# Attention with the mask added by VectorE, layers with two homes for weights, and a reordered first pass of the finishing stage

### Which function is being tuned?

```python
def _L0_attn_ref(x, w_q, w_kv, w_o, k_weights):       # 16 heads of 64
    q = x @ w_q * (1.0 / jnp.sqrt(jnp.asarray(d, x.dtype)))
    q = q.reshape(b, L, h, v).transpose(0, 2, 1, 3)
    kv = (x @ w_kv).reshape(b, L, h, v).transpose(0, 2, 1, 3)
    k = kv * (1.0 + k_weights)
    logits = jnp.einsum('bhik,bhjk->bhij', q, k)
    logits = jnp.where(mask, logits, jnp.asarray(-1000000.0, logits.dtype))   # mask: lower triangle
    a = jax.nn.softmax(logits, axis=-1)
    y = jnp.einsum('bhij,bhjv->bhiv', a, kv)
    y = y.transpose(0, 2, 1, 3).reshape(b, L, h * v)
    return y @ w_o
...
def _L1_attn_ref(x, Wq, bq, Wk, bk, Wv, bv, Wo, bo, ln1_s, ln1_b, W1, b1, W2, b2, ln2_s, ln2_b):
    for i in range(B):                                 # 8 layers
        residual = x
        Q = _feature_map(jnp.einsum('nsd,hdk->nshk', x, Wq[i]) + bq[i])
        Kf = _feature_map(jnp.einsum('nsd,hdk->nshk', x, Wk[i]) + bk[i])
        V = jnp.einsum('nsd,hdk->nshk', x, Wv[i]) + bv[i]
        KV = jnp.sum(Kf * V, axis=1)
        sumK = jnp.sum(Kf, axis=1)
        Z = 1.0 / (Q * sumK[:, None] + 1e-06)
        att = (Q * KV[:, None] * Z).reshape(n, s, H * K)
        y = jax.nn.gelu(att @ Wo[i] + bo[i])
        x = _layer_norm(y + residual, ln1_s[i], ln1_b[i])
        residual = x
        h = jax.nn.gelu(x @ W1[i] + b1[i])
        h = jax.nn.gelu(h @ W2[i] + b2[i])
        x = _layer_norm(h + residual, ln2_s[i], ln2_b[i])
...
# last part: x + ga * (the layers' output), layernorm, top-2 of 8 experts, out = sum of gate * expert
```

### Which lines change?

In attention the mask matmuls go. VectorE adds a mask of plus 1e6 to the negated logits (the scale of q has its sign turned), writes the sum to SBUF and takes the minimum of each row in the same instruction; ScalarE takes the exponential from that copy with scale -1; the scaling of the probabilities by the inverse sums moves from VectorE to GpSimd. TensorE's next logits wait for VectorE's minimum where they waited for ScalarE's exponentials. In the layers the split weights and the bias rows get two halves, used by layers of even and odd number; the next layer's are split one kind per unit, in units 4 to 6 of a layer, and its biases in unit 3. The loop body is two layers for TensorE, ScalarE and VectorE. In the finishing stage's first pass the state is scaled ahead of the modulation and turned two turns ahead where it was one.

```diff
-            dve.tensor_scalar(g["kw"][:], g["kw"][:], 1.0, float(D) ** -0.5, ALU.add, ALU.mult).then_inc(kw_step, 1)
+            dve.tensor_scalar(g["kw"][:], g["kw"][:], 1.0, -float(D) ** -0.5, ALU.add, ALU.mult).then_inc(kw_step, 1)
...
+            def scale_probs(j, k):                                              # GpSimd
+                s = k % 4
+                pool.wait_ge(c["inv_ready"], unit(j, k) + 2)
+                for tile, cols in ((0, slice(0, P)), (1, slice(P, 384))):
+                    part = probs[:, s, :, cols]
+                    last = pool.tensor_tensor(part, part, inv[:, s, tile, :].unsqueeze(2).broadcast_to(list(part.shape)), ALU.mult)
+                last.then_inc(c["norm_ready"], 1)
...
-                    act.activation(probs[:, s, head, 0:P], pair[k % 2][:, head, 0:P], ACT.Exp, bias=negmax[:, at, head:head + 1],
+                    act.activation(probs[:, s, head, 0:P], probs[:, s, head, 0:P], ACT.Exp, scale=-1.0, bias=negmax[:, at, head:head + 1],
                                    accum_out=sums[:, s, 0, head:head + 1])
...
-            def scale_probs(j, k):
+            def invert_sums(j, k):                                              # VectorE
                 s = k % 4
                 dve.wait_ge(c["probs_ready"], unit(j, k) + 2)
                 dve.reciprocal(inv[:, s, :, :], sums[:, s, :, :]).then_inc(c["inv_ready"], 1)
-                dve.wait_ge(c["inv_ready"], unit(j, k) + 2)
-                for head in range(2):
-                    dve.tensor_scalar(probs[:, s, head, 0:P], probs[:, s, head, 0:P], inv[:, s, 0, head:head + 1], None, ALU.mult)
-                    last = dve.tensor_scalar(probs[:, s, head, P:384], probs[:, s, head, P:384], inv[:, s, 1, head:head + 1], None, ALU.mult)
-                last.then_inc(c["norm_ready"], 1)
...
-            def find_max(j, k):
-                at = k % PAIRS
+            def mask_and_find_max(j, k):
+
+                s, at = k % 4, k % PAIRS
                 dve.wait_ge(c["logits_ready"], unit(j, k) + 2)
-                dve.tensor_reduce(negmax[:, at, 0:2], pair[k % 2][:, :, 0:P], AX.X, ALU.max, negate=True)
-                dve.tensor_reduce(negmax[:, at, 2:4], pair[k % 2][:, :, P:384], AX.X, ALU.max, negate=True).then_inc(c["negmax_ready"], 1)
+                dve.memset(logits_carrier[:, at:at + 1], 0.0)
+                for head in range(2):
+                    dve.tensor_tensor_reduce(probs[:, s, head, 0:P], pair[k % 2][:, head, 0:P], g["mask"][:, P:2 * P], 1.0, HUGE,
+                                             ALU.add, ALU.min, negmax[:, at, head:head + 1])
+                    last = dve.tensor_tensor_reduce(probs[:, s, head, P:384], pair[k % 2][:, head, P:384], g["mask"][:], 1.0, HUGE,
+                                                    ALU.add, ALU.min, negmax[:, at, 2 + head:3 + head])
+                last.then_inc(c["negmax_ready"], 1)
...
-                    pe.wait_ge(c["probs_ready"], u)
+                    pe.wait_ge(c["negmax_ready"], u)
...
-                for head in range(2):
-                    for cols in (0, 2 * P):
-                        last = pe.matmul(out[:, head, cols:cols + P], g["ident_b"][:], g["mask"][:],
-                                         start=False, stop=True, skip_group_check=True)
...
-        w_hi = sb("t_w_hi", [P, 3, CH], F32R)
-        w_lo = sb("t_w_lo", [P, 3, CH], F32R)
+        w_hi = sb("t_w_hi", [P, 2, 3, CH], F32R)
+        w_lo = sb("t_w_lo", [P, 2, 3, CH], F32R)
...
-        b3 = sb("t_b3", [P, 4, P], BF16)
+        b3 = sb("t_b3", [P, 2, 4, P], BF16)
...
-            with eng.Fori(0, LAYERS - 1) as layer:
-                for i in range(4, 12):
-                    step(layer * PER + i, 4 + i, closing=layer + 1 if i == 7 else None, opening=layer + 1 if i == 8 else None)
-            for t in range(UNITS - 4, UNITS + 4):
+            with eng.Fori(0, LAYERS // 2 - 1) as two:
+                for i in range(4, 4 + 2 * PER):
+                    step(two * (2 * PER) + i, i)
+            for t in range(UNITS - 2 * PER + 4, UNITS + 4):
                 step(t, t)
+
+        def prepares(at, kind):
+
+            return at % PER == 4 + kind and at < UNITS - PER
...
                     exp_keys(t, 3)                                              # ScalarE
-                    if closing is not None:
-                        swap(closing, 0)
+                    for k in range(3):
+                        if prepares(at, k):
+                            split_weights(layer_of(t) + 1, 1 - half_of(at), k)
                     exp_queries(t, 3)
-                    if closing is not None:
-                        swap(closing, 1)
...
                     finish_sums(t - 1, r)                                       # VectorE
-                if opening is not None:
-                    swap(opening, 2)
+                if prepares_bias(at):
+                    copy_bias(layer_of(t) + 1, 1 - half_of(at))
+                for k in range(3):
+                    if prepares(at - 1, k):
+                        split_weights(layer_of(t - 1) + 1, 1 - half_of(at - 1), k)
...
-                modulate(n)                                                     # finishing stage, ScalarE
                 if n + 2 < TURNS:
                     scale_state(n + 2)
+                modulate(n)
...
             turn_state(0)                                                       # finishing stage, TensorE
+            turn_state(1)
             pe.wait_ge(c["gate_in"], 16)
             for n in range(TURNS):
-                if n + 1 < TURNS:
-                    turn_state(n + 1)
+                if n + 2 < TURNS:
+                    turn_state(n + 2)
                 turn_x(n)
```

More of the change, by code:

```diff
@@ L36 @@
 MASKED = -1.0e6
+HUGE = 3.0e38
 MOD_EPS = 1e-5
@@ L113, in _ @@
                                base=0, pattern=[[-1, P]], channel_multiplier=1).then_inc(made, 1)
-            pool.affine_select(out=g["mask"][:], in_=g["mask"][:], compare_op=ALU.is_ge, fill=MASKED,
+            pool.affine_select(out=g["mask"][:, P:2 * P], in_=g["mask"][:, P:2 * P], compare_op=ALU.is_ge, fill=-MASKED,
                                base=0, pattern=[[-1, P]], channel_multiplier=1).then_inc(made, 1)
             pool.wait_ge(made, 2)
-            pool.tensor_copy(g["ident_b"][:], g["ident"][:]).then_inc(made, 1)
-            pool.wait_ge(made, 3)
         @block.scalar
@@ L186, in causal_attention_phase @@
         carrier = sb("a_carrier", [P, 1])
+        logits_carrier = sb("a_logits_carrier", [P, PAIRS])
         var_eps = sb("a_var_eps", [P, QT, 1])
@@ L245, in _, with find_rstd @@
         def _(pool):
-            with pool.Fori(0, BATCH) as b:
+            def scale_probs(j, k):
[5 more added lines that the diff above has]
+                last.then_inc(c["norm_ready"], 1)
+            def find_rstd(j, k):
+                b = image(j, k)
                 pool.wait_ge(c["stats_ready"], QT * b + QT + 1)
@@ L251, in _, with step @@
                 pool.tensor_tensor(rstd[:], var_eps[:], g["neghalf"][:, 0:QT].unsqueeze(2), ALU.pow).then_inc(c["rstd_ready"], 1)
+            def step(j, k):
+                if live(j, k - 2):
+                    scale_probs(j, k - 2)
+                if live(j, k + 8) and opens(k + 8):
+                    find_rstd(j, k + 8)
+            run(pool, step)
         @block.scalar
@@ L381, in step @@
                 if live(j, k - 2):
-                    scale_probs(j, k - 2)
+                    invert_sums(j, k - 2)
                 if live(j, k + 5) and opens(k + 5):
@@ L393, in step @@
                 if live(j, k):
-                    find_max(j, k)
+                    mask_and_find_max(j, k)
             run(dve, step)
@@ L506, in logits @@
                 for head in range(2):
-                    pe.matmul(out[:, head, P:384], q_t[rows[head], at, P:SEQ], kv_t[rows[head], at, :],
-                              start=False, stop=False, skip_group_check=True)
-                for head in range(2):
-                    for cols in (0, 2 * P):
-                        last = pe.matmul(out[:, head, cols:cols + P], g["ident_b"][:], g["mask"][:],
-                                         start=False, stop=True, skip_group_check=True)
+                    last = pe.matmul(out[:, head, P:384], q_t[rows[head], at, P:SEQ], kv_t[rows[head], at, :],
+                                     start=False, stop=True, skip_group_check=True)
                 last.then_inc(c["logits_ready"], 1)
@@ L1354, in run, with half_of, prepares_bias @@
                 step(t, t)
-            with eng.Fori(0, LAYERS - 1) as layer:
-                for i in range(4, 12):
-                    step(layer * PER + i, 4 + i, closing=layer + 1 if i == 7 else None, opening=layer + 1 if i == 8 else None)
-            for t in range(UNITS - 4, UNITS + 4):
+            with eng.Fori(0, LAYERS // 2 - 1) as two:
+                for i in range(4, 4 + 2 * PER):
+                    step(two * (2 * PER) + i, i)
```

(94 more changed lines are left out.)

2 lines of the change are left out of this document (1 added, 1 removed).

### What does the profiler show before the change?

The page is one execution under the profiler, slowest core; times in us unless marked ns, Lnnn a source line. Parts: engine busy times, 40 slices in busy tenths (PEclk is TensorE's granted clock), DMA queues, the critical chain, the costliest instruction groups (busy, mean ns, idle before and its releaser), DMA issues. The chain is left out here.

```text
span 3489.0 us, 52287 instructions
## 1 busy us (share of the span) xinstructions
PE 3042.0 (87%) x14880; PEld 2020.4 (58%) x14880; DVE 2761.3 (79%) x10106; ACT 2432.5 (70%) x4542; POOL 633.5 (18%) x745
## 2 busy tenths in 40 slices
PE   6999997345389999999999999999999999999747
PEld 5777775334156665655656656565565666666434
DVE  5777776482478988988989898898988989899537
ACT  5777775112268787887878878888787788788533
POOL 0000000257201112111111111211211211121125
PEclk9999999567599999999999999999999999999868
DMA  1000000213200000000000000000000000000000
GB/s 52 1 0 0 0 0 1 63 56 35 86 1 1 1 25 8 1 25 8 1 19 13 2 1 25 8 1 25 7 1 19 13 2 1 1 1 1 0 7 25
DMA packets 31588, 46.60 MB, mean 13 GB/s; under 512 B 5315, under 2 KB 21731, under 8 KB 31334
## 3 DMA queue, kind: packets, MB, share of 16 engines
q1 hardware_dynamic: 25702, 39.46, 3.4%
q0 software_dynamic: 5632, 4.20, 0.9%
HBM read 35.16 MB, written 8.49 MB: 13 GB/s over the span
## 5 line engine op out<-in xcount | busy, mean ns | idle before, releaser
L1743 DVE TENSOR_SCALAR t_feat_q<-t_recip,t_neg_mean 128x256 f32<-128x256 f32 x1024 | 393.7, 446 | 136.8 <-ACT t_recip L1599 129.7
L1446 PE MATMUL t_o_ps<-t_feat_q,t_wo 128*128 128x512 f32 x1024 | 475.4, 597 | 13.1 <-issue 10.4
L1591 ACT ACTIVATE t_recip<-t_feat_q,t_z_scale 128x256 f32<-128x256 f32 x1024 | 434.7, 498 | 1.7 <-DVE t_feat_q L1743 1.0
L1577 ACT ACTIVATE t_exp_k<-t_k_ps 128x1024 f32<-128x1024 f32 x256 | 259.9, 1015 | 250.5 <-PE t_k_ps L1423 250.5
L1706 DVE CUSTOM_DVE_ANT_0 t_junk<-t_v_ps,t_feat_k 128x256 f32<-128x256 f32 x1024 | 390.6, 419 | 22.3 <-PE t_v_ps L1423 22.3
L1696 DVE SCALAR_TENSOR_TENSOR t_feat_k<-t_exp_k,t_k_ps 128x256 f32<-128x256 f32 x1024 | 369.2, 417 | 31.0 <-ACT t_exp_k L1577 30.9
L1581 ACT ACTIVATE t_exp_q<-t_q_ps 128x1024 f32<-128x1024 f32 x256 | 261.7, 1022 | 92.8 <-PE t_q_ps L1423 92.5
L1732 DVE SCALAR_TENSOR_TENSOR t_feat_q<-t_exp_q,t_q_ps 128x1024 f32<-128x1024 f32 x256 | 312.7, 1221 | 8.8
L1446 PEld LDWEIGHTS t_o_ps<-t_feat_q,t_wo 128*128 128x128 f32 x1024 | 194.1, 190 | 188.5 <-issue 168.0
L1869 POOL TENSOR_TENSOR t_var_eps<-t_moments,t_ln_eps 128x4 f32<-128x4 f32 x128 | 69.2, 541 | 1266.3 <-DVE t_moments L1754 1266.3
L1421 PE MATMUL t_v_ps<-t_x_hi,t_w_hi 128*128 128x512 f32 x512 | 265.3, 518 | 26.8 <-DVE t_w_lo L1687 17.0
(11 more groups left out here) (371 smaller groups left out, 7253.9 us busy)
## 6 DMA issues: line engine op xcount, KB each, us to landing
t_raw_w<-in_wk SPq DMA_DIRECT2D x8, 512.0 KB, 3.6
t_raw_w<-in_wq SPq DMA_DIRECT2D x8, 512.0 KB, 4.4
t_raw_w<-in_wv SPq DMA_DIRECT2D x8, 512.0 KB, 5.6
t_raw_o<-in_wo SPq DMA_DIRECT2D x8, 512.0 KB, 3.3
t_raw<-in_w SPq DMA_DIRECT2D x16, 256.0 KB, 2.7
x<-in_x SPq DMA_DIRECT2D x4, 512.0 KB, 6.8
tokens_dram<-r_hn SPq DMA_DIRECT2D x8, 256.0 KB, 2.3
e_w_raw<-in_fc_w SPq DMA_DIRECT2D x4, 512.0 KB, 4.0
```

The costliest lines, as they stand in the source:

```text
L1446: last = pe.matmul(o_ps[:], wo[:, chunk, :], feat_q[:, s, chunk, :], start=(chunk == 0), stop=(chunk == NC - 1), skip_group_check=True)
L1577: act.activation(exp_k[:], k_ps[:], ACT.Exp, bias=-1.0).then_inc(c["k_exp"], 1)
L1591: last = act.activation(recip[:, q % 2, k * UNIT + n * SEQ:k * UNIT + (n + 1) * SEQ], feat_q[:, s, chunk, cols], ACT.Ln, bias=1.0, scale=z ...
L1743: last = dve.tensor_scalar(feat_q[:, s, chunk, cols], recip[:, q % 2, k * UNIT + n * SEQ:k * UNIT + (n + 1) * SEQ], -1.0, neg_mean[:, s, n ...
```

### How fast was the old version?

| | |
|---|---|
| median of 3 runs | 3498.7 us (3496.7 to 3503.24) |
| the profiled execution, its span | 3490.83 us, 3489.0 us |
| TensorE matmul busy, whole span | 3042.0 us (87%) |
| VectorE, ScalarE, GpSimd busy | 2761.3, 2432.5, 633.5 us |
| 1300 to 3200 us (layers): TensorE, VectorE, ScalarE, GpSimd busy | 1819.27, 1690.67, 1542.84, 325.09 us, granted clock 0.99 |
| 3340 to 3400 us (first pass of the finishing stage): TensorE busy | 7.08, 9.55 and 11.86 us of 20 each, granted clock 0.50 to 0.59 |

### What did the forecast say?

TensorE was taken to bound attention and to lose time at the layers' borders and in the finish's first pass. Savings of 42 + 42 + 6 + 10 = 100 us gave 3399 us, range 3372 to 3440.

### Faster or slower?

The kernel now needs 2.9% less time.

| | before | after |
|---|---|---|
| median | 3497.7 us (4 runs, 3490.86 to 3503.24) | 3396.91 us (4 runs, 3396.41 to 3397.72) |
| ratio | | 0.9713, 95% interval 0.9695 to 0.9731: 94 to 107 us faster |
| span of the profiled execution | 3489.0 us | 3395.9 us |

What follows compares the result with a forecast made beforehand.

Steps and rivals of the forecast that it cites:

- the matmuls which add the mask: Attention: taking 512 mask matmuls, 50.8 us busy and partly overlapping, from TensorE saves 42 us, 35 to 50.
- TensorE would stay the bound: Attention: TensorE, busy for 99.47 of 100 us against 75% for VectorE and ScalarE, still sets the time after the change.
- The moved work fits: Attention: GpSimd's scaling takes about 2 us per unit in a step of about 4; VectorE trades scaling for slower reductions.
- The forecast way to a slower kernel: Attention: GpSimd's scaling takes 4.8 us a unit and becomes the bound; about 60 us lost, 3520 us; chance of slower 0.05.
- 8 us lost at each of seven borders: Layers: 4.4 us extra idle and 3.6 of clock per border, 56 us in all, of which 42 us are saved.
- four loop ends: Layers: four loop ends less save 6 us more.
- the join leaving the chain of a turn: Finish, first pass: with the state two turns ahead, VectorE's join leaves the chain TensorE's transpose waits for; 10 us saved.

### Why was the prediction right, and where two of its terms were mis-sized?

**The main cause.** The kernel is 101 us faster (3497.7 to 3396.9) because TensorE, the bound of attention and of the layers, has less to do in the one and waits less in the other. Each part was also run alone against the kernel before: the attention part gave a ratio of 0.9893, the layers' part 0.9847, the finish's 0.9956. Their product is 0.9699, against 0.9713 (0.9695 to 0.9731) for the whole change, so the parts simply add up. The largest is the second home for the weights.

**Attention: the matmuls rightly priced, TensorE's new waits left out.** The prediction said that the matmuls which add the mask are worth 42 us, 35 to 50, and that TensorE would stay the bound. The stage got 30.9 us shorter in the trace, below that range. What the matmuls took is right. By the starts in the traces, the stretch from the last matmul of a unit's logits to the next one that is not of the mask shrank from 80.2 to 40.1 us over 128 units: 40.1 us, or 78 ns for each of the 512. The rest of the stage, in which no work of TensorE's changed, grew from 464.5 to 473.4 us, and this the prediction had put at nothing. 6.1 of these 8.9 us are one wait: once in each of 14 images TensorE stands still ahead of the values' transposes until ScalarE has copied the attention's output out of PSUM, and the start there, which came 0.28 us after the one before it, now comes 0.72 us after it.

Two causes of that wait could be told apart. With only the mask matmuls left out of the old kernel, so that the attention sees every token, attention was 32.4 us shorter in the trace and the kernel took 3462 us, beside 3461 with the real change; the start came 0.59 us after the one before it. In every one of these cases, in all three kernels, the start follows the end of the copy by 0.25 us. So most of the delay comes with the shorter step itself: TensorE reaches that point earlier against ScalarE's step. The step from 0.59 to 0.72 us is as long as the delay of ScalarE's exponentials, which now read the logits from SBUF: with the reads of their sums the four of a unit take 1.85 us where they took 1.72, and the copy comes behind them. This second cause is read from the sizes and was not run alone.

Two figures for the mask matmuls mislead. Their mean duration, 222 ns, overlaps the next ones, which start earlier. The spacing inside a group of four is 56 ns, but a group with the handover to the next work takes 0.33 us in most units. The Trainium skill, in "TensorE: Matmul & The Clock Gate", section "Wait — 56ns, not 53.3ns?", gives 55.6 ns between starts of bf16 matmuls of 128 columns at full clock. Inside a group this trace agrees, with its 56 ns; an estimate by that page, 512 x 55.6 ns = 28.5 us, would have been short of the 40.1 us that the groups took, and near the net 30.9 by chance.

**The moved work fits: right.** Forecast were 2 us per unit for GpSimd's scaling in a step of about 4; it takes 1.7 us in 4.0. TensorE is busy for 98.3 of 100 us, ScalarE for 82. The forecast way to a slower kernel, GpSimd at 4.8 us per unit, did not come near. Leaving the mask out altogether saves 32.4 us in the stage, the real change 30.9 to 31.5, so all the moved work costs about 1 us.

**The layers: right in mechanism, near in size.** The prediction read 8 us lost at each of seven borders from 20-us stretches, 4.4 as idle time and 3.6 as clock, and counted 42 of the 56 us as saved, with 6 more for four loop ends. Over all seven borders the same reading gives 6.2 to 7.9 us each, 52 in all. The trace shows 45.5 us less in the stage and 2.8 more at its end. The 45.5 come, within 0.5 us, from 21.5 us of waits for the split weights, 20.0 us of lost clock and 6.6 us at loop ends, less 2.1 us of longer waits elsewhere. The causes were separated by runs. The longer loop body alone gave a ratio of 0.9965 and shortened the stage by 6.2 us, with the waits and the falls of the clock left as they were. Splits cut to 8 of 1024 columns, in the old place and with one home, shortened it by 35.2 us. So most of a border's cost was the length of the splits in TensorE's path and the clock that fell behind them, and a second home for the weights takes them out of that path altogether. The splits still cost VectorE, 87% busy, its time: TensorE's waits for the features of the queries are 37.1 us with them in full units, 35.0 with them at the borders, and 27.9 with them cut to 8 columns. So they cost up to 9 us in full units and up to 7 at the borders.

**The finish: right, and larger.** Forecast were 10 us from the join leaving the chain of a turn. Alone it shortened the first pass from 65.7 to 51.2 us, by 14.5. In the whole change TensorE's wait for the normalised x fell from 23.1 to 3.0 us, and the wait for the scaled state, which still sits behind the modulation on ScalarE, rose from 6.0 to 12.6.

**The sum.** By the traces the terms are 31 + 48 + 14.5 us, about 93; the forecast was 42 + 48 + 10 = 100. So attention and the finish were off by 11 and 4.5 us in opposite directions. The medians differ by 101 us and not by 93, as the profiled execution of before was the fastest of its four. The layers are the part whose time varies, and it varies with the clock. In four traces with the old layers the stage took 2314.1, 2314.6, 2317.4 and 2321.4 us, and 35.6, 35.2, 39.0 and 43.2 us of it were lost to the clock, added up over stretches of 20 us; without them it is 2278 to 2279 us each time. In the two with the new layers it took 2268.6 and 2267.2 us with 17.0 and 15.6 lost, 2252 us without them. In 21 further executions of the kernel before, the mean granted clock went from 0.938 at 3488 us to 0.932 at 3506 us, while the four of after spread over 1.3 us. So it is likely that the remaining 7 us are further falls of the clock in the old layers in a typical execution. No trace of a slower execution of the kernel before shows it. The hit on 3399 us is thus partly luck: 7 us that no term forecast made up for the 7 by which the terms together came out too large.

### What carries over to other kernels?

Where TensorE is the bound, price a group of matmuls that goes away by the timeline: from its first start to the start of what follows, here 0.33 us for four in most units, 40 us in all. The mean duration (222 ns each) and the spacing inside the group (56 ns) both miss that. Then look for the places where TensorE will arrive too early for another engine: here they took 9 of the 40 us back. At a border between phases, add up idle time and granted clock over the same short stretches: here the clock's share, 20 us, was as large as the waits that caused it, 21.5 us. Preparation that fits into a second buffer can be spread over units of an engine that is 87% busy; here this added 2 us of waits and took away 21.5, with 20 us of lost clock.

### What was unexpected?

Little waiting carried much lost clock. In the old layers a wait of 2.46 us at a border was followed by matmuls 0.42 us apart instead of 0.23. With the splits cut to 8 columns the waits for them fell only by about half, from 21.5 to 9.9 us in all, but the clock lost in the layers fell from 23.4 to 3.6 us, none of it at a border. ScalarE's exponential from SBUF took 500 ns for 256 columns where it had taken 489 from PSUM, while its read of the accumulator went from 223 to 192 ns. These durations overlap and sum to less than before, but by the starts an exponential and its read took 492 ns where they had taken 450, and 385 where it was 343 for 128 columns: 42 ns more each time, and 0.13 us more for a unit's four together.
